# Patches laid out by the host, packed small loads in order of need, and later splits in a fused token, attention and expert kernel

### Which function is being tuned?

```python
# x (16, 3, 96, 96), txt (16, 32, 256), all f32
patches = _patchify(x, 16)                     # (16, 36, 768)
tok = einsum('bnd,de->bne', patches, W) + b    # W (768, 256)
h = concatenate([cls, tok], 1) + pos           # 37 tokens per image
h = layernorm(h) * gamma + beta
h = concatenate([h, txt], 1)                   # 69 tokens per image
h = h + retention(layernorm(h))                # q,k,v,g,o: 256x256; 16 heads
h = h + ffn(layernorm(h))                      # shared GEGLU + argmax of 8 experts, 256 -> 1024 -> 256
```

### What was edited?

The host lays x out as patches, so the kernel's regrouping, transposes and copies into pt go, and pt is loaded group by group. It packs the row bias, gamma, beta and bv into one array, the six vectors into another, q, k, v weights into one and g, o into another, and repeats bo over the rows. Loads are issued in the order of use and signal semaphores of their own. The zero fills wait for the g and o weights. The splits of the shared expert's first two weights move from ahead of the first layer norm (ScalarE) and ahead of the first residual (GpSimd) to behind step 0 and behind the first residual.

```diff
@@ sync
-            sp.dma_start(const[:, :], a["const"]).then_inc(s["const_in"], 16)
-            for r in range(HP):
-                sp.dma_start(img[r * B:(r + 1) * B, :, :],
-                             x_in[:, :, r * PATCH:(r + 1) * PATCH, :].rearrange("b c r w -> b c (r w)")).then_inc(s["img_in"], 16)
-            for n, v in enumerate(("tok_b", "bq", "bk", "bg", "ga", "ba")):
-                sp.dma_start(vec_rows[n * KD:(n + 1) * KD, :], ...
-            sp.dma_start(w_tok[:, :, :], ...).then_inc(s["rest_in"], 16)
-            ...   # row_bias, cls, gam_b, bet_b, bv_b, bo_b: rest_in too
-            sp.dma_start(h[NC:S, :, :], ...).then_inc(s["txt_in"], 16)
-            for w, v in ((w_q, "Wq"), (w_k, "Wk"), (w_v, "Wv"), (w_g, "Wg"), (w_o, "Wo"), (w_r, "Wr")):
-                sp.dma_start(w[:, :, :], ...).then_inc(s["attn_in"], 16)
+            def load_patches(g):
+                sp.dma_start(pt[:, g, :, :], a["x"][:, g, :, :]).then_inc(s[f"x{g}_in"], 16)
+
+            load_patches(0)
+            sp.dma_start(w_tok[:, :, :], ...).then_inc(s["tok_in"], 16)
+            sp.dma_start(const[:, :], a["const"]).then_inc(s["const_in"], 16)
+            sp.dma_start(vec_rows[:, :], a["vecs"]).then_inc(s["vecs_in"], 16)
+            sp.dma_start(wide[:, :], a["wide"]).then_inc(s["wide_in"], 16)
+            sp.dma_start(tok[0:1, 0, :], a["cls"][0]).then_inc(s["cls_in"], 16)
+            sp.dma_start(h[NC:S, :, :], ...).then_inc(s["txt_in"], 16)
+            for g in range(1, NG):
+                load_patches(g)
+            sp.dma_start(w_qkv[:, :, :], a["Wqkv"]).then_inc(s["qkv_in"], 16)
+            sp.dma_start(w_go[:, :, :], a["Wgo"]).then_inc(s["go_in"], 16)
+            sp.dma_start(w_r[:, :, :], ...).then_inc(s["go_in"], 16)
+            sp.dma_start(bo_b[:, :], a["bo_wide"]).then_inc(s["bo_in"], 16)
@@ gpsimd
-            pool.wait_ge(s["rest_in"], 112)
-            pool.wait_ge(s["txt_in"], 16)
             pool.wait_ge(s["zero_set"], 1)
+            pool.wait_ge(s["go_in"], 32)
             ...   # the three zero fills
+            pool.wait_ge(s["wide_in"], 16)
+            pool.wait_ge(s["bo_in"], 16)
+            x4(1)
+            residual_bias(0)
             lower(0, 0, 0)
             lower(0, 1, 0)
-            x4(1)
-            residual_bias(0)
@@ tensor
+            def x2(bank, groups, n):
+                for g in groups:
+                    pe.wait_ge(s[f"x{g}_in"], 16)
+                g0, g1 = groups[0], groups[-1] + 1
+                out = GB * NP * (g1 - g0)
+                for k in range(KX):
+                    for m in range(KD):
+                        last = mm(bank[:, m, 0:out].rearrange("p (g n) -> p g n", g=g1 - g0), w_tok[:, k, m * P:(m + 1) * P],
+                                  pt[:, g0:g1, k, :], k == 0, k == KX - 1)
+                last.then_inc(s["tokmm"], 1)
+            pe.wait_ge(s["tok_in"], 16)
+            x2(pV, (0,), 1)
             pe.wait_ge(s["const_in"], 16)
-            pe.wait_ge(s["vecs_in"], 96)
-            pe.transpose(pV[:, 0, 0:6 * KD], vec_rows[:, :], ident[0:6 * KD, 0:6 * KD]).then_inc(s["vec_t"], 1)
+            pe.wait_ge(s["vecs_in"], 16)
+            pe.transpose(pT[:, 0, 0:6 * KD], vec_rows[:, :], ident[0:6 * KD, 0:6 * KD]).then_inc(s["vec_t"], 1)
             pe.wait_ge(s["vec_ok"], 1)
-            x1()
-            pe.wait_ge(s["rest_in"], 112)
-            pe.wait_ge(s["pt_act"], 4)
-            pe.wait_ge(s["pt_dve"], 4)
-            x2(pV, (0, GB), range(KX))
-            x2(pS, (GB, B), range(KX // 3))
             x3(0)
-            x2(pS, (GB, B), range(KX // 3, KX))
+            x2(pS, (1, 2, 3), 2)
             x6(0)
-            pe.wait_ge(s["attn_in"], 96)
+            pe.wait_ge(s["qkv_in"], 16)
+            pe.wait_ge(s["go_in"], 32)
@@ scalar
-            regroup(1)
-            x1()
             embedded(0, 1, pV, (0, GB), tokT[:, 0, :, 1:NC], "emb0_act")
-            split_hi(0, 0)
-            split_hi(0, 1)
             ...
             step(0, first=True)
+            split_hi(0, 0)
+            split_hi(0, 1)
@@ vector
-            dve.wait_ge(s["rest_in"], 112)
+            dve.wait_ge(s["wide_in"], 16)
+            dve.wait_ge(s["cls_in"], 16)
             dve.tensor_tensor(row_bias[0:1, :], row_bias[0:1, :], tok[0:1, 0, :], ALU.add).then_inc(s["cls_ok"], 1)
-            regroup(0)
-            regroup(2)
-            x1()
```

More of the change, by code:

```diff
@@ L170, in build @@
         tick = late_sb("tick", [1, 5])
-        img = sb("img", [QR, C, PATCH * HW], at=slots[0])
-        img_p = sb("img_p", [QR, C, PATCH * HW], at=slots[0])
-        pt = front_sb("pt", [P, KX, B * NP])
+        pt = front_sb("pt", [P, NG, KX, GB * NP])
         w_tok = front_sb("w_tok", [P, KX, D])
         zero = front_sb("zero", [P, D])
-        w_q, w_k, w_v, w_g, w_o = (front_sb(n, [P, KD, D]) for n in ("w_q", "w_k", "w_v", "w_g", "w_o"))
+        w_qkv = front_sb("w_qkv", [P, KD, 3 * D])
+        w_go = front_sb("w_go", [P, KD, 2 * D])
+        w_q, w_k, w_v = (w_qkv[:, :, n * D:(n + 1) * D] for n in range(3))
+        w_g, w_o = (w_go[:, :, n * D:(n + 1) * D] for n in range(2))
         w_r = late_sb("w_r", [P, KD, E])
@@ L180, in build @@
         vec = late_sb("vec", [P, 6 * KD])
[L181 to L184, removed]
+        wide = front_sb("wide", [S, 4 * D])
+        row_bias, gam_b, bet_b = (wide[0:NC, n * D:(n + 1) * D] for n in range(3))
+        bv_b = wide[:, 3 * D:4 * D]
         bo_b = late_sb("bo_b", [S, D])
@@ L262, in build @@
         names = (
-            "const_in vecs_in img_in rest_in txt_in attn_in w0_in w1_in w2_in "
+            "const_in vecs_in x0_in x1_in x2_in x3_in tok_in wide_in cls_in bo_in txt_in qkv_in go_in w0_in w1_in w2_in "
             "eps_set col_set zero_set zero_out zero_y "
-            "vec_t vec_ok cls_ok imgp_act imgp_dve xtr pt_act pt_dve tokmm "
+            "vec_t vec_ok cls_ok tokmm "
             "emb0_act emb0_dve emb_act emb_dve tokT_ok "
@@ L300, in build @@
                 s[f"{n}_{k}"] = sem(f"{n}_{k}")
-        x_in = a["x"]
         tokens = xs[0:T, :].rearrange("(b t) d -> t b d", t=S)
@@ L309, in _ @@
         def _(sp):
+            def load_patches(g):
+                sp.dma_start(pt[:, g, :, :], a["x"][:, g, :, :]).then_inc(s[f"x{g}_in"], 16)
+            load_patches(0)
+            sp.dma_start(w_tok[:, :, :], a["tok_W"].rearrange("(k p) n -> p k n", p=P)).then_inc(s["tok_in"], 16)
             sp.dma_start(const[:, :], a["const"]).then_inc(s["const_in"], 16)
-            for r in range(HP):
-                sp.dma_start(img[r * B:(r + 1) * B, :, :],
-                             x_in[:, :, r * PATCH:(r + 1) * PATCH, :].rearrange("b c r w -> b c (r w)")).then_inc(s["img_in"], 16)
@@ L314, in _ @@
-            for n, v in enumerate(("tok_b", "bq", "bk", "bg", "ga", "ba")):
[L315 to L323, removed]
-            sp.dma_start(h[NC:S, :, :], a["txt"].rearrange("b t d -> t b d")).then_inc(s["txt_in"], 16)
-            for w, v in ((w_q, "Wq"), (w_k, "Wk"), (w_v, "Wv"), (w_g, "Wg"), (w_o, "Wo"), (w_r, "Wr")):
-                sp.dma_start(w[:, :, :], a[v].rearrange("(k p) n -> p k n", p=P)).then_inc(s["attn_in"], 16)
+            sp.dma_start(vec_rows[:, :], a["vecs"]).then_inc(s["vecs_in"], 16)
@@ new lines, in _ @@
+            sp.dma_start(wide[:, :], a["wide"]).then_inc(s["wide_in"], 16)
+            sp.dma_start(tok[0:1, 0, :], a["cls"][0]).then_inc(s["cls_in"], 16)
+            sp.dma_start(h[NC:S, :, :], a["txt"].rearrange("b t d -> t b d")).then_inc(s["txt_in"], 16)
+            for g in range(1, NG):
+                load_patches(g)
+            sp.dma_start(w_qkv[:, :, :], a["Wqkv"]).then_inc(s["qkv_in"], 16)
+            sp.dma_start(w_go[:, :, :], a["Wgo"]).then_inc(s["go_in"], 16)
+            sp.dma_start(w_r[:, :, :], a["Wr"].rearrange("(k p) n -> p k n", p=P)).then_inc(s["go_in"], 16)
@@ L804, in norm @@
                 last.then_inc(s[done], 1)
[L806 to L814, removed]
             def embedded(m, n_mm, src, batches, dst, done):
@@ L819, in embedded @@
                 act.wait_ge(s["tokmm"], n_mm)
-                act.activation(dst.rearrange("p b (hp wp) -> p wp hp b", wp=HP),
-                               src[:, m, 0:(b1 - b0) * NP].rearrange("p (wp hp b) -> p wp hp b", hp=HP, b=b1 - b0),
+                act.activation(dst, src[:, m, 0:(b1 - b0) * NP].rearrange("p (b n) -> p b n", b=b1 - b0),
                                ACT.Identity, bias=vec[:, m:m + 1]).then_inc(s[done], 1)
@@ L924, in _ @@
             act.wait_ge(s["eps_set"], 1)
-            regroup(1)
-            x1()
-            act.wait_ge(s["xtr"], 2 * KX)
             act.wait_ge(s["vec_ok"], 1)
@@ L1076, in recip @@
                                              in1=l["r"][0:n, :], op0=ALU.mult, op1=ALU.mult).then_inc(s[name + "_nmr"], 1)
[L1078 to L1086, removed]
             def embedded(m, n_mm, src, batches, dst, done):
@@ L1091, in embedded @@
```

(37 more changed lines are left out.)

### Where does the old version spend its time?

One profiled execution on the slowest core, in us unless ns is written; L12 is line 12 of the kernel. 1 busy time (PEld: TensorE's weight loads), 2 busy tenths in 40 slices (PEclk: granted clock), 3 DMA queues, 4 the chain that ended last, 5 costly groups with the idle time before them and its releaser, 6 DMA issues.

```text
span 480.0 us, 7529 instructions
## 1 busy us (share of the span) xinstructions
PE 364.3 (76%) x2293; PEld 295.7 (62%) x2294; DVE 226.9 (47%) x436; ACT 175.7 (37%) x300; POOL 152.0 (32%) x66
## 2 busy tenths in 40 slices
PE   0049087597498489787488999399999699979983
PEld 0046065375375366565477888277888588868873
DVE  0033626557736924935226335053546463654435
ACT  0214414343434433324344232254634453652320
POOL 0025200300210110010001773776638736772042
PEclk9999778599579659659589999789999999989996
DMA  8899400000110010040411224688266838480044
GB/s 129 153 277 378 175 0 2 0 2 0 33 39 1 8 63 11 15 151 5 142 36 44 74 67 24 196 276 280 81 240 199 282 120 267 134 287 22 22 145 134
DMA packets 34709, 54.14 MB, mean 113 GB/s; under 512 B 3770, under 2 KB 27664, under 8 KB 34692
## 3 DMA queue, kind: packets, MB, share of 16 engines
q1 hardware_dynamic: 28508, 44.64, 30.5%
q0 software_dynamic: 3232, 5.50, 4.4%
q10 hardware_dynamic: 2952, 3.79, 2.3%
HBM read 42.41 MB, written 10.34 MB: 110 GB/s over the span
## 4 chain that ended last, share of the span: by engine, by line
PE 42%; DVE 16%; POOL 10%; DMA 9%; issue 9%; ACT 8%; SPq 4%; ACTq 2%; POOLq 0%; DVEq 0%
PE pS L496 20%; PE pV L496 13%; POOL w_parts L448 6%; POOL xs L468 4%; PE pT L496 4%; DMA raw<-in_W 3%; ACT xn L802 3%; DVE pr L1179 3%; DMA row_d<-rows_sb 2%; PE pT L734 2%; DMA bo_b<-in_bo 2%; ACTq L898 2%; SPq L321 2%; ACT w_parts L831 1%; DMA raw<-in_w1s 1%
## 5 line engine op out<-in xcount | busy, mean ns | idle before, releaser
L448 POOL TENSOR_TENSOR w_parts<-raw,w_parts 128x2048 f32 (+1 forms) x20 | 100.5, 5042 | 52.5 <-ACT w_parts L831 52.4
L496 PE MATMUL pS<-w_parts,xT_hi 128*128 (+1 forms) x352 | 102.5, 415 | 16.5 <-DVE xT_lo L1109 16.5
L496 PEld LDWEIGHTS pS<-w_parts,xT_hi 128*128 128x128 f32 x352 | 66.4, 198 | 30.1 <-issue 17.8
L496 PE MATMUL pV<-w_parts,hT_hi 128*128 (+1 forms) x352 | 68.4, 293 | 5.4 <-issue 3.1
L496 PEld LDWEIGHTS pV<-w_parts,hT_hi 128*128 128x128 f32 x352 | 54.7, 192 | 6.4 <-issue 6.1
L922 ACT ACTIVATE gl<-pS 128x512 f32<-128x512 f32 x44 | 26.2, 597 | 87.8 <-PE pS L496 76.7
L496 PE MATMUL pS<-w_parts,xT_lo 128*128 (+1 forms) x176 | 57.1, 407 | 0.0
L1116 DVE TENSOR_TENSOR hid<-pS,gl 128x512 f32<-128x512 f32 x44 | 30.2, 687 | 42.1 <-ACT gl L922 36.9
L831 ACT ACTIVATE w_parts<-raw 128x2048 f32 (+1 forms) x20 | 38.3, 1915 | 32.0 <-DMA raw<-in_W 23.6
L496 PE MATMUL pV<-w_parts,hT_lo 128*128 (+1 forms) x176 | 49.6, 282 | 0.0
L1121 DVE TENSOR_TENSOR hT_lo<-pT,hT_hi 128x512 fp32r<-128x512 f32 x44 | 30.2, 686 | 37.5 <-ACT hT_hi L1007 30.6
(11 more groups left out here) (167 smaller groups left out, 534.1 us busy)
## 6 DMA issues: line engine op xcount, KB each, us to landing
raw<-in_W SPq DMA_DIRECT2D x24, 1024.0 KB, 5.3
ys<-y_sb SPq DMA_DIRECT2D x20, 128.0 KB, 2.2
xr<-xs SPq DMA_DIRECT2D x19, 128.0 KB
raw<-in_w1s SPq DMA_DIRECT2D x2, 1024.0 KB, 7.7
raw<-in_w2s SPq DMA_DIRECT2D x2, 1024.0 KB, 9.5
raw<-in_w3s SPq DMA_DIRECT2D x2, 1024.0 KB, 13.3
xs<-zero POOLq DMA_DIRECT2D x1, 2048.0 KB, 13.0
img<-in_x SPq DMA_DIRECT2D x6, 288.0 KB, 9.3
```

The lines of the kernel that those rows point to most:

```text
L448: pool.tensor_tensor(lo, raw[m][:, :], hi.bitcast(F32), ALU.subtract).then_inc(s["w12_lo"], 1)
L496: return pe.matmul(o, l, r, start=start, stop=stop)
```

### How fast was the old version?

| | us |
|---|---|
| time, median of 3 runs (lowest, highest) | 479.49 (478.29, 480.09) |
| profiled execution, its own time | 481.85 |
| profiled execution, span | 480.0 |
| TensorE busy | 364.3 (76%) |
| VectorE busy | 226.9 (47%) |
| ScalarE busy | 175.7 (37%) |
| GpSimd busy | 152.0 (32%) |

### What was expected?

Loads and one serial chain were taken to bound the kernel until the q projections; 27 us gained there, less a hold of 1 to 3 us in step 1, gave 26 us net and 453.5 us, range 447 to 460 us.

### What happened to the run time?

Faster: a run takes 4.6% less time than it did.

| | us | ratio to before, 95% interval |
|---|---|---|
| before, median of 10 runs (lowest, highest) | 480.6 (478.29, 483.94) | |
| after, median of 10 runs (lowest, highest) | 457.72 (456.87, 462.09) | 0.9537 (0.9504, 0.9569) |
| span of the profiled execution, before, after | 480.0, 456.4 | |

What follows compares the result with a forecast made beforehand.

Steps and rivals of the forecast that it cites:

- The bound: Until the q projections at 62.45 us: loads and one serial chain bind; attention steps and expert tiles are hardly touched.
- The last patch landing: In the head: 3.6 MB queued ahead at 244 GB/s takes 14.7 us, so the last patch lands at about 19 us.
- The first group's layer norm: In the head: the first group's tokens start at 8 to 10 us and their layer norm ends near 23 us.
- The product: In the head, groups 1 to 3: 24 records take 9.0 us, since 16 took 5.97, ending near 28 us.
- the 27 us forecast for the head: The q projections start near 35.5 instead of 62.45 us, a gain of 27 us.
- The hold in step 1: In step 1: GpSimd's moved subtractions hold VectorE for 1 to 3 us; ScalarE's two 1.9 us copies fit into idle time.
- the hold of 2.7 us: In the old head: GpSimd's 8.99 us of subtractions held VectorE's 4-element lt_nmrs for 2.68 us.
- the 1 forecast: In step 1: the moved splits give back part of the head's 27 us, leaving 26 us net.
- The rival: In the head: loads stay at 129 GB/s, last patch at 30 us, time 464 us; no separate chance given.

### Why was the prediction right, and where its terms were off?

**The main cause.** The kernel is 22.9 us faster (480.6 to 457.72 us) because the serial head ahead of the first q projections became 24.4 us shorter (62.45 to 38.02 us). The old head waited until 28.6 us for the last of seven loads on one semaphore, regrouped and transposed the image until 36.0, and then went through the first group's layer norm. The new one waits until 19.7 us for the last patch load and goes through one product. That this landing sets its end is shown by a run that only moved the txt load behind the patches: the last patch landed 2.8 us earlier and the q projections started 3.2 us earlier.

**The three parts need one another.** Undone one at a time in the changed kernel, the q projections started later by 12.6 us (patches regrouped on the chip), 10.1 us (splits at their old places) and 8.8 us (loads in their old order and semaphores). These add up to 31.5 us, more than the 24.4 gained, since each part left out can put another wait on the same chain. Made alone in the old kernel, the host's patches brought 11.1 us at the q projections and a ratio of 0.9852 (0.9772 to 0.9931), the later splits 2.65 us and no time clear of noise. The loads were not changed alone.

**The bound was read rightly.** The prediction said that the head was bound by loads and one chain, and that attention and experts would hardly move. From the first attention step to the routing only 2.6 us changed (25.0 us ahead, then 22.4).

**The last patch landing came out right, in part by luck.** It was put at 19 us, from 3.6 MB queued ahead at the 244 GB/s of a mixed stretch of the old trace, and measured at 19.7. But up to then the DMA engines moved 265 GB/s on average, 5.2 MB in all, 1.6 MB more than was counted. Loads that stood behind the patches in the queue ran alongside them: the weights of g and o, issued at 6.6 us, landed at 18.8, before the last patch. Bytes and rate were both put too low, and the two errors cancelled.

**The first group's layer norm was 3.4 us late, without harm.** It was put at 23 us and ended at 26.4: cls landed at 14.6 us, a table load of ScalarE (1.28 us) stood on the way, and the transposes began only at 15.5. The product of groups 1 to 3 ended at 30.7, so this cost nothing.

**The product was mis-sized.** For the product of groups 1 to 3, 9.0 us were taken from old records at full clock; it took 10.9, because its first four microseconds ran at a granted clock of 0.50 to 0.54, the 1.2 GHz level, after TensorE had sat idle for 3.8 and 3.2 us. With 0.7 us from the landing this is nearly all of the difference between the 27 us forecast for the head and the 24.4 measured.

**The hold in step 1 was right.** The splits moved into step 1, and GpSimd's subtractions were expected to hold VectorE there for 1 to 3 us, as they had held lt_nmrs, a small operation of the layer norm, for 2.68 us in the old head. It took 1.23 instead of 0.15 us in step 1 and ended with GpSimd's subtraction; ScalarE's copies fit into its idle time, as said. The Trainium skill, "SBUF — State Buffer", section "SBUF: two separate sides", has VectorE and GpSimd share a port pair as an exclusive lock, for VectorE operations with two SBUF inputs too when GpSimd's instruction reads SBUF. By that rule such an operation waits for the end of GpSimd's instruction, and the traces agree: lt_nmrs ended at 50.44 us with GpSimd's subtraction at 50.41 in the old head, and at 95.81 with 95.79 in the new step 1.

**What the prediction left out.** Step 0, the first attention step, lost 1.4 us in its q and k projections, where the granted clock was 0.50 instead of 0.80 (8 records in 3 us instead of 12). In both kernels these projections begin 2.9 us after TensorE resumed work; why the clock rose later in the changed one is not shown. For the head, the prediction also named only the hold of 2.7 us as what the splits cost there. Moved alone in the old kernel, the splits were worth just that (q projections 2.65 us earlier) and nothing in the time (ratio 0.9989, 0.9963 to 1.0016). In the new kernel their move is worth 10.1 us, since ScalarE would otherwise wait for the second expert weight, which lands at 30.3 us, before it takes a deviation that is due at 21.1.

**How the miss of 4.2 us adds up.** The forecast was 26 us off 479.49 us, the median of three runs of the kernel before; ten runs gave 480.6, so 1.1 us of the distance between 453.5 and 457.72 us is the starting value. Of the gain, 3.1 us are missing (22.9 for 26). In the profiled executions the head gave 24.4 us for 27, the way from the q projections to step 0 another 0.6, step 0 took 1.4, the stretch from step 1 to the routing 1.2 for the 1 forecast, and the stretch behind the routing gave 1.2, which comes to 23.6 us. So the head's mis-sized product and step 0's clock are the main terms. The time lies in the range of 447 to 460.

**The loads that might have stayed slow did not.** The rival was that the loads stay at 129 GB/s, with the last patch at 30 us and 464 us in all. It missed: the first loads, patches and w_tok, came at 381 GB/s, and with the old load order, where the patches stand right behind const, 314 GB/s at 2 to 6 us. The image had gone as rows to 16 partitions per load, the patches go to all 128. The Trainium skill, "SBUF — State Buffer", section "Door 1: The DMA port swizzle", states that partitions 0 to 15 reach 4 of 16 ports, at 104 GB/s, and 128 partitions all of them. The traces agree in direction, 129 against 381 GB/s. The 129 lies above the page's 104, and here six loads to different sets of 16 partitions stood in the queue together; packet sizes and row strides changed as well, and no run here parts them.

### What carries over to other kernels?

When loads are moved earlier, look at everything that stands in program order ahead of the chain on the same engine, above all work that waits for a later load: work that just fits before the change (0.9 us of idle time behind it) can hold the new chain by 10 us. Give each load the chain waits for a semaphore of its own, and put ahead of it only what is needed sooner; the old order and the shared semaphore together cost 8.8 us here. Spread the destination of a first load over all partitions: the rate rose from 129 to over 300 GB/s with such a layout, though other things changed with it. When a landing is forecast from bytes in a queue, count that later loads run alongside. And price what follows an idle gap of TensorE at its lower clock.

### What did the runs show of the hardware that was not expected?

- Small broadcast loads may empty the queue behind them. With the loads as of old and host patches, the DMA engines were busy for a share of only 0.36 at 10 to 14 us, at 104 GB/s, between 345 GB/s at 6 to 10 us and 237 GB/s at 14 to 18. Just ahead of it, from 6.7 to 10.4 us, SyncE spent 1.59 and 2.03 us on issuing the broadcasts of beta and bv. That the one caused the other was not tried. In the changed kernel, which has no broadcast loads, the share at 10 to 14 us was 0.98.
- The hold by GpSimd does not touch every operation of VectorE. During the subtractions, statistics, reciprocals and operations with PSUM as input ran at their usual times; the 4-element lt_nmrs was held by up to 2.6 us, and the 37 x 1024 multiplication of L1094 took 3.35 instead of 1.22 us with the splits put back, and ended 1.1 us behind GpSimd.
- The first product, for group 0, with 24 records of 144 columns, took 3.13 us before, behind the transposes, and 4.81 us after, where it is TensorE's first work (6.13 us with the loads as of old), though the rows give a granted clock of 1.00. The cause was not tried; in the changed kernel it is off the chain.
